# Graph network on one core: VectorE operands of the first pass moved from SBUF to PSUM

## The edit

`amount` becomes a `tensor_scalar` (minimum with 2, plus 0, summed) with one operand in SBUF in place of a `scalar_tensor_tensor` with twice the same. Clearing multiplies with the maxima in PSUM (the comparison still reads ScalarE's copy in SBUF). The sum of maxima and linear part goes over the linear part in PSUM, where the reduction and the centring read it, so TensorE's next turning waits for the centring and not for the sum.

```diff
-        tmp = carve(P, 3, G * D)
+        tmp = carve(P, 2, G * D)
...
-                t0, t1, t2 = (groups(tmp[:, i, :]) for i in range(3))
+                t0, t1 = (groups(tmp[:, i, :]) for i in range(2))
+                most, t2 = product[:, :, 0:D], product[:, :, D:2 * D]
...
-                    ins = v.scalar_tensor_tensor(out=rel[:, q, g, :], in0=rel[:, q, g, :], scalar=2.0, in1=rel[:, q, g, :],
-                                                 op0=ALU.min, op1=ALU.min, accum_out=count[:, q, g:g + 1])
+                    ins = v.tensor_scalar(rel[:, q, g, :], rel[:, q, g, :], 2.0, 0.0, ALU.min, ALU.add, accum_out=count[:, q, g:g + 1])
...
-                v.scalar_tensor_tensor(out=t1, in0=t0, scalar=FMAX, in1=t0,
+                v.scalar_tensor_tensor(out=t1, in0=t0, scalar=FMAX, in1=most,
                                        op0=ALU.is_le, op1=ALU.mult).then_inc(p1_guard, 1)
...
-                v.scalar_tensor_tensor(out=t2, in0=t1, scalar=0.0, in1=product[:, :, D:2 * D],
+                v.scalar_tensor_tensor(out=t2, in0=t1, scalar=0.0, in1=t2,
                                        op0=ALU.max, op1=ALU.add).then_inc(p1_used, 1)
...
-                hold(p1_used, done(b - 1))
+                hold(p1_cent, done(b - 1))
...
-            hold(p1_used, NB)
+            hold(p1_cent, NB)
```

## The computation

```python
x_i, x_j = x[dst], x[src]
msg = relu(concatenate([x_i, x_j - x_i], -1) @ W_edge + b_edge)
agg = segment_max(msg, dst, num_segments=N)         # 0 where a node has no edge
h = layernorm(x + agg + x @ W_res + b_res)
ax = segment_sum(w[:, None] * h[src], dst, N)
ax = alph * segment_sum(w[:, None] * ax[src], dst, N)
out = layernorm(h + clip(nan_to_num(ax - h), -10, 10))
```

## The kernel as it stood

| | |
|---|---|
| median of three runs | 3275.46 us |
| profiled execution | 3269.11 us, span 3267.4 us |
| busy over the span | POOL 76%, PE 71%, DVE 50%, ACT 25% |
| stretch 300 to 600 us: busy | POOL 228.02, PE 223.86, DVE 206.28, ACT 142.55 us |
| chain that ended last, whole span: POOL early L432 | 12% |
| granted TensorE clock, 300 to 600 us | 0.75 |

### One profiled run, no edit

One profiled execution on the slowest core, in us unless ns is written; L12 is line 12 of the kernel. 1 busy time (PEld: TensorE's weight loads), 2 busy tenths in 40 slices (PEclk: granted clock), 3 DMA queues, 4 the chain that ended last, 5 costly groups with the idle time before them and its releaser, 6 DMA issues.

```text
span 3267.4 us, 50001 instructions
## 1 busy us (share of the span) xinstructions
PE 2311.5 (71%) x12152; PEld 1901.6 (58%) x12152; DVE 1648.4 (50%) x6518; ACT 806.6 (25%) x2164; POOL 2498.5 (76%) x2071
## 2 busy tenths in 40 slices
PE   6777777777776565656563877777777776763998
PEld 5656565565654555555553867776767766761333
DVE  6666667666766444444442433233333333322998
ACT  3444444444442000000000000000000000002999
POOL 7777777777777888888888778888888878886443
PEclk8777777777776555555555877777777777776999
DMA  7666666666775555555554545545544544434887
GB/s 208 206 206 205 206 206 208 205 204 205 222 212 167 89 88 88 88 88 87 88 86 83 130 103 108 109 98 109 109 109 98 109 108 109 98 75 107 297 298 255
DMA packets 410867, 479.58 MB, mean 147 GB/s; under 512 B 164690, under 2 KB 253394, under 8 KB 410818
## 3 DMA queue, kind: packets, MB, share of 16 engines
q1 hardware_dynamic: 216946, 311.68, 31.6%
q0 software_dynamic: 150528, 64.35, 18.0%
q10 hardware_dynamic: 43344, 103.04, 8.4%
HBM read 298.33 MB, written 180.49 MB: 147 GB/s over the span
## 4 chain that ended last, share of the span: by engine, by line
POOL 46%; issue 17%; DMA 13%; DVE 11%; PE 9%; ACT 2%; SPq 0%; DVEq 0%; ACTq 0%; POOLq 0%
POOL ax L439 15%; POOL early L432 12%; POOL axe L439 11%; POOL hd L446 8%; DMA ax<-sums,addi_b 8%; DMA axe<-sums,addi_a 4%; PE pQ L952 4%; DVE late L874 3%; PE pD L941 2%; DVE early L734 2%; DVE late L881 2%; PE pD L1029 1%; ACT early L526 1%; DVE late L899 1%; DVE late L843 1%
## 5 line engine op out<-in xcount | busy, mean ns | idle before, releaser
L432 POOL DMA_INDIRECT early<-in_x,gidx x784 | 760.0, 969 | 239.3 <-issue 238.2
L439 POOL DMA_INDIRECT ax<-sums,addi_b x392 | 617.9, 1576 | 132.4 <-issue 116.2
L439 POOL DMA_INDIRECT axe<-sums,addi_a x392 | 612.0, 1561 | 119.6 <-issue 104.7
L1029 PE MATMUL pD<-vals,early 128*128 128x64 f32 x1960 | 337.2, 348 | 300.1 <-ACT sums L583 300.0
L583 ACT ACTIVATE sums<-pD 128x256 f32<-128x256 f32 x196 | 75.1, 383 | 1866.8 <-DMA ax<-sums,addi_b 1115.5
L1029 PEld LDWEIGHTS pD<-vals,early 128*128 128x128 f32 x1960 | 323.3, 260 | 320.0 <-issue 320.0
L1007 PE MATMUL pB<-ident,middle 128*64 128x128 f32 x3136 | 468.8, 322 | 31.4 <-DMA middle<-axe 31.4
L446 POOL DMA_INDIRECT hd<-hsc,sput x392 | 381.8, 974 | 123.5 <-issue 104.3
L1007 PEld LDWEIGHTS pB<-ident,middle 128*64 128x64 f32 x3136 | 445.4, 168 | 40.7 <-issue 31.6
L843 DVE SCALAR_TENSOR_TENSOR early<-srow,scolf,pQ 128x128 f32<-128x128 int32 (+3 forms) x392 | 198.2, 543 | 500.0 <-PE pD L1029 500.0
L952 PE MATMUL pQ<-early 112*128 112x225 f16 x1568 | 279.6, 362 | 212.3 <-DVE tot L756 209.3
(11 more groups left out here) (119 smaller groups left out, 3109.7 us busy)
## 6 DMA issues: line engine op xcount, KB each, us to landing
srow<-in_src_row SPq DMA_DIRECT2D x294, 256.0 KB, 3.9
middle<-axe SPq DMA_DIRECT2D x392, 128.0 KB
axe<-zero ACTq DMA_DIRECT2D x96, 512.0 KB
late<-in_xt SPq DMA_DIRECT2D x98, 256.0 KB, 3.7
hd<-late SPq DMA_DIRECT2D x98, 256.0 KB, 4.5
ax<-zero ACTq DMA_DIRECT2D x98, 256.0 KB
keep<-nf_row SPq DMA_DIRECT2D x196, 128.0 KB, 3.1
late<-hd SPq DMA_DIRECT2D x98, 256.0 KB, 3.0
```

What stands on the lines that cost most here:

```text
L432: nc.gpsimd.indirect_dma_start(rows[:, r, g % G, half_row:half_row + D], None, x, at(gidx[:, b * 2 * G + g:b * 2 * G + g + 1])).then_inc(p ...
L439: nc.gpsimd.indirect_dma_start(table_, at(addi[ph][:, col:col + 1]), sums[:, b % 2, g, :], None, compute_op=ALU.add).then_inc(into, 16)
L1029: ins = nc.tensor.matmul(half(pD, q)[:, i * D:(i + 1) * D], lhs, vals[:, q, j * D:(j + 1) * D], start=(j == i), stop=(j == js[-1]))
```

## Forecast, written ahead of the run

GpSimd's gathers were taken to bound the first pass (999 us). Of 15 us of excess in its calls the change was to take 6 us, VectorE's own saving being off the path: 3269 us, range 3250 to 3290 us.

## Timing with the edit

The kernel needs nearly the same time, 0.22% less.

The changed kernel took 3267.35 us (median of 13 runs) beside 3275.53 us for the kernel before (median of 13 runs): ratio 0.9978, 95% interval 0.9969 to 0.9987, or about 7 us less (8 us between the two medians). The profiled execution has a span of 3265.8 us after 3267.4, only 1.6 us less: its last gather starts 7.3 us earlier, but the later passes, whose instructions the change leaves alone, took 5.7 us longer in this execution.

A forecast was written before the change was run, and what follows sets the result against it.

The forecast's parts named there:

- The bound: First pass: GpSimd's 784 gather calls of 0.969 us, each behind about 0.305 us of issue, make 999 us without a wait.
- the loop of VectorE, TensorE and ScalarE: First pass: count, search, root, VectorE again; nearly as long as GpSimd's 10.2 us a batch, on average no slower.
- The later release of PSUM to TensorE: First pass: pM is released later than before, but still earlier than TensorE needs it, so no cost.
- one long call a batch: GpSimd's gathers: most last 0.95 us, one in each batch 1.08 us, beginning while VectorE runs two SBUF operands.
- a third to a half of 15 us: GpSimd's gathers: all excess is 784 x (0.969 - 0.95) = 15 us; the change was to take 6 us of it.
- VectorE's own time: First pass: quicker counts might save 0.15 us each, 0.6 us a batch, off the path, turning into waiting for the gather.
- The way to the other side: First pass: quick-form count and GpSimd collide, 98 x 0.26 = 25 us added, kernel 3301 us; slower by over 0.3%: chance 0.23.

The follow-up runs named there:

- The count alone: The kernel before with only the counting operation changed to one SBUF operand: 3270.12 us beside 3276.56, ratio 0.9982.
- the PSUM part alone: The changed kernel with the count put back to twice the same SBUF operand: 3277.26 us beside 3276.56, ratio 0.9995.

## Looking back

### Why the prediction came out right, and where a step missed

The forecast was 6 us less (3269 us, range 3250 to 3290); measured were 7 us less by the ratio 0.9978, and 3267.35 us.

**The main cause.** The eight gather calls of GpSimd per batch bound the first pass, and a call is held when it starts while VectorE runs an operation with two operands in SBUF and has more than about 0.12 us of it left. The change makes six such operations of each batch (four counts, the clearing, the centring) into ones that read a single operand from SBUF, and the 784 calls took 752.3 us in place of 760.0. The unchanged operation of two SBUF operands, the product that makes the layer's output rows (L703), shows the same: all 39 calls that began under it in the changed kernel were held. The cause is proved by the pair of added operations: 98 more VectorE operations of 1.21 us with two SBUF operands lengthened the calls by 46.5 us and the kernel to 3320.16 us, and 98 of 1.20 us with one left the calls at 750.9 us and the kernel at 3270.61. The two also differ in what they write, but the centring, in which only the place of one operand changed, agrees: it held all 11 calls that began early under it before, and none of 7 after.

This is what the Trainium skill, page "SBUF — State Buffer", section "Who interferes with whom", states: VectorE with two SBUF inputs contends with a GpSimd instruction that reads SBUF, and with at most one input, outside the two-port modes, it does not. For this rule the traces agree, if the gather call is taken as such an instruction (its indices lie in SBUF): 103 calls were held by the two-operand count, for 5.78 us, and none by the one-operand count. The same section also reports a probe in which `tensor_tensor` did not stall a DMA. Here the measurement differs: L703 is a `tensor_tensor`, and in the changed kernel it held GpSimd's gather calls for 7.05 us.

**The bound.** The prediction said that GpSimd's calls set the first pass and that the loop of VectorE, TensorE and ScalarE is no slower. That held for the end: the last gather started 7.3 us earlier (994.6 us after 1001.9), the first call of the next pass too (1041.65 us after 1048.92), and TensorE waited 44 times for a gather in place of 16. It held by little, though. In the kernel before, the gather calls had only 40.2% of the chain that ended last between 30 and 990 us, and their issue 17.3%; up to about 480 us it went mostly through the loop (TensorE's search had 14.0% of the whole), and GpSimd waited once for TensorE, for 0.3 us. So the two were about equally long there. In the changed kernel the calls have 75.5% and their issue 24.0%, and nearly nothing else is left. So that the loop would keep up with the faster calls was not sure beforehand. It did, even with 118 us more of VectorE work. The later release of PSUM to TensorE, which the prediction held to be harmless, was: TensorE's waits between 300 and 900 us list none for the centring.

**The step that missed: how the excess is split.** The prediction counted one long call a batch and put it beside the operations that the change leaves alone. It said that the call under the count was already at its floor of 0.95 us, and took a third to a half of 15 us. The reading of the count was wrong. It rested on a call of the kernel before that started at 503.50 us and took 0.95 us, beside a count that began only at 503.88 us. The call had started under the count ahead of that one, when 0.11 us of it were left, too little to hold a call:

```profile
503.23 0.38 DVE L734 SCALAR_TENSOR_TENSOR early<-early 128x224 f32<-128x224 f32 x1
```

In fact the counts held 103 calls, by 0.02 to 0.2 us each, 5.78 us together, three quarters of what the change removed; in all there were about two long calls a batch (191 over 0.965 us), and not one. One batch does not show it, because the calls drift against VectorE's batch. The whole excess was 18.18 us over a floor of 0.945 us, and the operations that the change touches had 7.72 us of it, 42%. So the fraction of a third to a half was right, but the prediction had no row for it: on its own reading, with nothing under the count, the clearing and the centring alone were left, and they had 1.94 us. That 6 us came out close is in part luck. The unchanged operation L703 held 42 calls for 7.33 us, and went on to hold 39 for 7.05.

**VectorE's own time.** The prediction allowed 0.15 us off each count if it ran as quickly as the one-operand conversion to half precision; measured were 8 ns (374 after 382), so there was nothing to save. That it would have been off the path anyway was right: 118 us of one-operand work more cost nothing that could be measured.

**The way to the other side.** The prediction feared 25 us if the one-operand count took the quick form in which the conversion (L687) and GpSimd get in each other's way. That form did not come: 374 ns for 224 elements, and no call held of the 152 that started under it. The fear itself had ground: by the fit of the long calls, the conversion has one operand and yet held 22 of them for 3.16 us in the changed kernel, and its own length ran from 0.41 to 0.70 us. The same section of the Trainium skill, "Who interferes with whom" of the page "SBUF — State Buffer", names the difference: `tensor_scalar` can enter a two-port mode, but not in the form that also writes out its accumulator; the count writes its accumulator and the conversion does not. The traces agree so far as they go: the count held 0 of those 152 calls, the conversion 22.

**The parts do not add up.** The count alone gave a ratio of 0.9982, the PSUM part alone 0.9995 (0.9986 to 1.0004). In the latter the count held 111 calls for 7.20 us in place of 103 for 5.78. A likely reason is that the calls after one that is no longer held start earlier and may meet another operation; no run isolates it, and each trace is of one execution. Why the calls fall as often on L703 as they do was not tried, nor whether moving one of its operands would give its 7 us back.

### What to carry to other kernels

Where GpSimd's indirect DMAs bound a stage, look at the spread of its calls, not at their median: if some are longer than the rest, see whether they start under a VectorE operation with two SBUF operands, and price it by the time that operation has left. Then give one of the operands a place in PSUM, or choose a form with one operand; VectorE's speed need not change for it to pay. Do it for all such operations of the batch at once, since a part alone can be worth nothing: with the count left as it was, the ratio was 0.9995. Expect little from short operations: here six of them a batch gave 7 us of 3275, or 0.2%.

### What the runs showed of the hardware that was not expected

A call can be held at its end too. The timeline of the run with the added two-operand operation:

```profile
503.76 1.91 POOL L433 DMA_INDIRECT early<-in_x,gidx  x1 [0.30 <-issue]
504.47 0.39 DVE L763 TENSOR_REDUCE var<-late 128x4 f32<-128x256 f32 x1
504.78 1.21 DVE L785 SCALAR_TENSOR_TENSOR scratch<-zero 128x1024 f32<-128x1024 f32 x1
```

This call started 1.02 us ahead of the operation and lasted 1.91 us, to 505.67, 0.32 us short of the operation's end by the rounded lines. So did most of those held: 73 calls started before it and ended 0.33 to 0.35 us (one 0.29) before its end, with up to 1.03 us of excess and 41.4 us together, and only 7 started under it and ended 0.82 to 0.83 us behind it, with 0.98 to 1.05 us. Two moments of a call can so be held, one near its start and one near its end. Of the short two-operand operations of the kernel before, only the first kind was seen; long calls that fit each kind stand beside the conversion L687. What the engine does at these two moments is not shown.
